# Binary 3x3 convolution after group norm: the first two blocks signed in one instruction, row-below copies reordered, two of them on GpSimd

### What is the reference?

```python
# x: (8, 32, 384, 384) float32, W: (32, 32, 3, 3) float32
def _gn(v, G=16, eps=1e-5):
    B_, C_, H_, W_ = v.shape
    g = v.reshape(B_, G, C_ // G, H_, W_)
    m = jnp.mean(g, axis=(2, 3, 4), keepdims=True)
    s = jnp.var(g, axis=(2, 3, 4), keepdims=True)
    return ((g - m) / jnp.sqrt(s + eps)).reshape(v.shape)

# ste_sign(t) has the value sign(t)
xb, wb = ste_sign(_gn(x)), ste_sign(W)
out = x + lax.conv_general_dilated(xb, wb, (1, 1), [(1, 1), (1, 1)],
                                   dimension_numbers=('NCHW', 'OIHW', 'NCHW'))
```

### What was edited?

Blocks 0 and 1 are signed by one instruction; the copies are still cut in pieces of 1, 1, 2, ... blocks, so signs and copies now have lists of their own. VectorE copies block 1's row 0 into block 0's window ahead of block 1's other rows. `LEADS` puts the row-below copies of the pieces up to block 15 behind more of the adds. The row-below copies of pieces 4 (blocks 6 and 7) and 6 (blocks 10 and 11) go to GpSimd, after its other copies of that piece. The waits follow.

```diff
@@ -21,7 +21,8 @@
 
 DMAS = (8, 32, 32, 8, 4, 4, 4, 2, 1, 1)
 LOADS = (8,) + (16,) * 4 + (8, 4, 4, 4, 2, 1, 1)
-SIGNS = (1, 1) + (2,) * 7 + (4,) * 20
+SIGNS = (2,) * 8 + (4,) * 20
+COPIES = (1, 1) + SIGNS[1:]
 ADDS = (1,) * 8 + (2,) * 43 + (1, 1)
 STORES = (1, 1) + (2,) * 15 + (4,) * 8 + (8,) * 3 + (2, 2, 2, 1, 1)
 
@@ -32,9 +33,10 @@
 
 DVE_ROWS = 3
 POOL_ROWS = 16
-
-
-LEADS = (1, 2, 0, 2) + (3,) * (len(ADDS) - 4)
+POOL_BELOW = (4, 6)
+
+
+LEADS = (1,) * 3 + (2,) * 8 + (3,) * (len(ADDS) - 11)
 
 
 WARM = {5: 4, 6: 5, 7: 4, 8: 4}
@@ -64,7 +66,7 @@
 def build(nc, x, weights, out):
     F32, BF16, FP8, I32 = mybir.dt.float32, mybir.dt.bfloat16, mybir.dt.float8e4, mybir.dt.int32
     ACT, ALU, AX = mybir.ActivationFunctionType, mybir.AluOpType, mybir.AxisListType
-    dmas, loads, signs = spans(DMAS), spans(LOADS), spans(SIGNS)
+    dmas, loads, signs, copies = spans(DMAS), spans(LOADS), spans(SIGNS), spans(COPIES)
     adds, stores = spans(ADDS), spans(STORES)
     early = len(loads) - LATE
     with ExitStack() as stack:
@@ -102,7 +104,7 @@
         signed = sem("signed")
         dve_rows, pool_rows, act_rows = sem("dve_rows"), sem("pool_rows"), sem("act_rows")
         pool_above = sem("pool_above")
-        below_copied = sem("below_copied")
+        below_copied, pool_below = sem("below_copied"), sem("pool_below")
         convolved, added, stored = sem("convolved"), sem("added"), sem("stored")
 
         in_blocks = image.rearrange("p (k w) -> p k w", w=W)
@@ -132,9 +134,13 @@
 
 
 
+        def is_signed(k):
+
+            return signed, next(s for s, (_, last) in enumerate(signs) if k < last) + 1
+
         def rows(i):
 
-            first, end = signs[i]
+            first, end = copies[i]
             return words_a[rows_012, first:end, data], words_b[rows_012, first:end, data]
 
         def above(i):
@@ -153,6 +159,12 @@
             if i < DVE_ROWS:
                 return dve_rows, i + 1
             return (pool_rows, i + 1 - DVE_ROWS) if i < POOL_ROWS else (act_rows, i + 1 - POOL_ROWS)
+
+        def below_is_copied(i):
+
+            if i in POOL_BELOW:
+                return pool_below, POOL_BELOW.index(i) + 1
+            return below_copied, i - sum(p < i for p in POOL_BELOW)
 
         block = stack.enter_context(nc.Block())
 
@@ -185,14 +197,14 @@
                                            ALU.is_gt, ALU.subtract).then_inc(weights_signed, 1)
 
             def copy_piece(i):
-                if i < DVE_ROWS:
-                    dve.wait_ge(signed, i + 1)
-                    nc.vector.tensor_copy(*rows(i)).then_inc(dve_rows, 1)
                 if i == 1:
 
                     dve.wait_ge(dve_rows, 1)
                     nc.vector.tensor_copy(*below(1)).then_inc(below_copied, 1)
-                elif i:
+                if i < DVE_ROWS:
+                    dve.wait_ge(*is_signed(copies[i][0]))
+                    nc.vector.tensor_copy(*rows(i)).then_inc(dve_rows, 1)
+                if i > 1 and i not in POOL_BELOW:
                     dve.wait_ge(*rows_are_copied(i - 1))
                     dve.wait_ge(*rows_are_copied(i))
                     if i == 2:
@@ -203,7 +215,7 @@
 
             piece = 0
             for g, (first, end) in enumerate(adds):
-                while piece < len(signs) and signs[piece][0] <= end + LEADS[g]:
+                while piece < len(copies) and copies[piece][0] <= end + LEADS[g]:
                     copy_piece(piece)
                     piece += 1
                 dve.wait_ge(convolved, g + 1)
@@ -236,9 +248,9 @@
                     first, end = signs[i]
                     nc.scalar.activation(slots_b[:, first:end, LEFT:PITCH], in_blocks[:, first:end],
                                          ACT.Sign, bias=minus_mean[:], saturate=False).then_inc(signed, 1)
-                if i > POOL_ROWS:
-                    act.wait_ge(signed, i)
-                    nc.scalar.copy(*rows(i - 1)).then_inc(act_rows, 1)
+                if i >= POOL_ROWS:
+                    act.wait_ge(*is_signed(copies[i][0]))
+                    nc.scalar.copy(*rows(i)).then_inc(act_rows, 1)
 
         @block.gpsimd
         def _(pool):
@@ -250,12 +262,16 @@
             pool.wait_ge(zeroed, 4)
             for i in range(len(signs)):
                 pool.wait_ge(signed, i + 1)
-                if DVE_ROWS <= i < POOL_ROWS:
-                    nc.gpsimd.tensor_copy(*rows(i)).then_inc(pool_rows, 1)
+                if DVE_ROWS <= i + 1 < POOL_ROWS:
+                    nc.gpsimd.tensor_copy(*rows(i + 1)).then_inc(pool_rows, 1)
                 nc.gpsimd.tensor_copy(*above(i)).then_inc(pool_above, 1)
+                if i + 1 in POOL_BELOW:
+                    pool.wait_ge(*rows_are_copied(i))
+                    pool.wait_ge(*rows_are_copied(i + 1))
+                    nc.gpsimd.tensor_copy(*below(i + 1)).then_inc(pool_below, 1)
 
             pool.wait_ge(pool_above, len(signs))
-            pool.wait_ge(*rows_are_copied(len(signs) - 1))
+            pool.wait_ge(*rows_are_copied(len(copies) - 1))
             nc.gpsimd.memset(words_b[row_0, BLOCKS - 1:BLOCKS, data], 0).then_inc(last_zeroed, 1)
 
         @block.tensor
@@ -285,17 +301,17 @@
 
                     pe.wait_ge(added, next(h for h, (_, last) in enumerate(adds) if end - BANKS <= last) + 1)
                 for k in range(first, end):
-                    piece = next(i for i, (_, last) in enumerate(signs) if k < last)
-                    if k == signs[piece][0]:
+                    piece = next(i for i, (_, last) in enumerate(copies) if k < last)
+                    if k == copies[piece][0]:
                         pe.wait_ge(*rows_are_copied(piece))
                         if piece:
-                            one_block = signs[piece][1] - k == 1
-                            pe.wait_ge(pool_above, piece if one_block else piece + 1)
-                            pe.wait_ge(below_copied, piece)
+                            highest = max(k - 1, copies[piece][1] - 2)
+                            pe.wait_ge(pool_above, next(s for s, (_, last) in enumerate(signs) if highest < last) + 1)
+                            pe.wait_ge(*below_is_copied(piece))
                     if k == BLOCKS - 1:
                         pe.wait_ge(last_zeroed, 1)
-                    elif k + 1 == signs[piece][1]:
-                        pe.wait_ge(below_copied, piece + 1)
+                    elif k + 1 == copies[piece][1]:
+                        pe.wait_ge(*below_is_copied(piece + 1))
                     for dx in range(TAPS):
                         for tile, window in enumerate((win_a, win_b)):
                             at = (tile * TAPS + dx) * TILE
```

### What did one profiled run look like?

How to read it: one execution, slowest core, us unless ns; L and a number is a source line. 1 busy time by engine, 2 the same in 40 slices (tenths; PEclk the granted TensorE clock), 3 DMA queues, 4 the chain that set the end, 5 groups by cost and what they waited for, 6 DMA issues and landing times.

```text
span 127.3 us, 1633 instructions; the slowest of 8 cores (125.2 to 127.3 us)
## 1 busy us (share of the span) xinstructions
PE 60.8 (48%) x622; PEld 37.2 (29%) x622; DVE 72.0 (57%) x97; ACT 61.8 (49%) x67; POOL 20.7 (16%) x51
## 2 busy tenths in 40 slices
PE   0001000000110000169789999999999999992000
PEld 0001000000110000145336556565666666661000
DVE  0031000009900009984659999999999999995000
ACT  4031000009700009964599999999999991000000
POOL 3000000000000000000038776633312321000000
PEclk9999999999999999999999999999999999999555
DMA  4999988979989969899203699999999999999971
GB/s 129 350 299 293 371 278 293 448 278 355 371 278 371 340 209 305 305 334 309 99 3 124 241 392 378 319 347 391 368 334 341 346 319 380 344 355 333 343 256 50
DMA packets 6343, 38.11 MB, mean 299 GB/s; under 512 B 704, under 2 KB 1600, under 8 KB 5440
## 3 DMA queue, kind: packets, MB, share of 16 engines
q1 hardware_dynamic: 6336, 38.01, 88.4%
HBM read 19.14 MB, written 18.87 MB: 299 GB/s over the span
## 4 chain that ended last, share of the span: by engine, by line
DVE 45%; DMA 36%; issue 3%; another core or an unknown queue 3%; ACT 2%; SPq 1%; DVEq 0%; PE 0%; POOL 0%
DMA matrix_and_image<-x_pieces 36%; DVE matrix_and_image L211 29%; DVE sums L178 10%; DVE win_b L201 6%; ACT win_b L237 2%; SPq L164 1%; DVEq L70 0%; PE psum L277 0%; POOL win_a L254 0%; ACT scaled_totals L227 0%; DVEq L197 0%
## 5 line engine op out<-in xcount | busy, mean ns | idle before, releaser
L303 PE MATMUL psum<-win_a,sign_weights 128*64 128x384 fp8e4 x288 | 49.0, 328 | 0.8 <-DVE win_b L201 0.5
L303 PE MATMUL psum<-win_b,sign_weights 128*64 128x384 fp8e4 x288 | 49.0, 328 | 0.0
L178 DVE TENSOR_REDUCE sums<-matrix_and_image 128x1 f32<-128x3072 f32 (+3 forms) x11 | 20.5, 1895 | 42.6 <-DMA matrix_and_image<-x_pieces 42.6
L211 DVE TENSOR_TENSOR matrix_and_image<-psum,matrix_and_image 128x768 f32<-128x768 f32 (+1 forms) x53 | 44.0, 864 | 0.0
L222 ACT ACTIVATE psum<-matrix_and_image 128x3072 f32<-128x3072 f32 (+3 forms) x11 | 17.3, 1571 | 42.3 <-DMA matrix_and_image<-x_pieces 41.9
L237 ACT ACTIVATE win_b<-matrix_and_image,minus_mean 128x1536 fp8e4<-128x1536 f32 (+2 forms) x29 | 37.4, 1346 | 0.0
L303 PEld LDWEIGHTS psum<-win_a,sign_weights 128*64 128x64 bf16 x288 | 29.5, 109 | 19.4 <-DVE win_b L201 6.3
L273 PE MATMUL psum<-sums,matrix_and_image 128*128 128x2 f32 x18 | 4.6, 323 | 53.0 <-DVE sums L178 53.0
L303 PEld LDWEIGHTS psum<-win_b,sign_weights 128*64 128x64 bf16 x288 | 29.5, 109 | 0.0
L255 POOL COPY win_a<-win_b 32x384 int32<-32x384 int32 (+3 forms) x29 | 13.6, 467 | 80.6 <-ACT win_b L237 79.9
L273 PEld LDWEIGHTS psum<-sums,matrix_and_image 128*128 128x128 f32 x18 | 4.4, 287 | 54.3 <-DVE sums L178 43.5
(11 more groups left out here) (13 smaller groups left out, 3.0 us busy)
## 6 DMA issues: line engine op xcount, KB each, us to landing
matrix_and_image<-x_pieces SPq DMA_DIRECT2D x2, 6144.0 KB, 36.6
out_rows<-matrix_and_image SPq DMA_DIRECT2D x18, 384.0 KB, 4.3
out_rows<-matrix_and_image SPq DMA_DIRECT2D x8, 768.0 KB, 6.6
out_rows<-matrix_and_image SPq DMA_DIRECT2D x3, 1536.0 KB, 9.6
matrix_and_image<-x_pieces SPq DMA_DIRECT2D x3, 768.0 KB, 54.5
matrix_and_image<-x_pieces SPq DMA_DIRECT2D x1, 1600.0 KB, 7.5
matrix_and_image<-x_pieces SPq DMA_DIRECT2D x1, 1536.0 KB, 50.4
out_rows<-matrix_and_image SPq DMA_DIRECT2D x4, 192.0 KB, 4.9
```

The lines of the kernel that those rows point to most:

```text
L178: nc.vector.tensor_reduce(total, part, AX.X, ALU.add).then_inc(dve_summed, 1)
L211: nc.vector.tensor_tensor(in_blocks[:, first:end], psum[:, bank:bank + end - first, 0:W], in_blocks[:, first:end], ALU.add).then_inc(added, 1)
L303: done = nc.tensor.matmul(psum[tile * TILE:(tile + 1) * TILE, k % BANKS, 0:W], sign_weights[:, at:at + TILE], window[:, start:start + W], ...
```

### How long did it take before?

| What | Before |
| --- | --- |
| Time, median of 3 runs | 127.8 us (126.88 to 128.06) |
| Span of the profiled execution, slowest core | 127.3 us |
| Spans of the 8 cores | 125.2 to 127.3 us |
| VectorE / ScalarE / TensorE / GpSimd busy | 72.0 / 61.8 / 60.8 / 20.7 us |
| HBM read and written by the core | 19.14 and 18.87 MB |
| L211, the 53 adds on VectorE | 44.0 us, 864 ns each |
| L201, 27 row-below copies on VectorE | 9.7 us, 358 ns each |
| L255, 29 row-above copies on GpSimd | 13.6 us, 467 ns each |
| First store issued / last add begun | 67.0 us / 115 us |

### What did the forecast say?

The store queue sets the end, after a starved stretch that VectorE feeds. Gains of 0.17 + 0.23 + 0.7 = 1.1 us at most, half taken off, give 0.5 us: 127.8 to 127.3 us, between 126.6 and 128.1.

### Faster or slower?

New time over old: 1.0106, so slower.

The changed kernel takes 128.81 us (median of 18 runs, 127.88 to 131.09), the kernel before 127.82 us beside it: ratio 1.0106, 95% interval 1.0083 to 1.013. It is 1.1% slower. The profiled execution took 129.01 us; its longest span is 126.9 us.

What follows compares the result with a forecast made beforehand.

Steps and rivals of the forecast that it cites:

- The merged sign: At the first signs: one sign of two blocks takes 0.83 us against 1.00, so everything from block 2 comes 0.17 us earlier.
- The wait and the two copies taken from VectorE: On VectorE: 0.23 us wait for GpSimd before the second add goes, and two row-below copies leave, 0.7 us in all.
- The step from VectorE to the end: VectorE, busy through 68 to 75 us, feeds the starved DMA engines; only filling that hole of 4.0 us moves the end.
- the starved stretch: From 66 to 75 us, ahead of the full store queue: DMA engines starve, leaving 4.0 us of transfer time unused.
- The way to the slower side: Late row-below copies at blocks 3, 5, 9: three 0.4 us waits starve stores 1.2 us, end 128.8; slower by over 1%: 0.05.

### Why was the prediction wrong?

It forecast 127.3 us, between 126.6 and 128.1, with 0.83 on no change beyond 1%; the kernel took 128.81 us, outside the range and on the side that had been given 0.05.

**The main cause.** The slowdown comes from two parts of the change together: the two row-below copies on GpSimd, and the new LEADS, which place the row-below copies up to block 15 behind more of the adds. With both, and blocks 0 and 1 signed by two instructions as before, the kernel still took 1.0111 of the time before (1.0057 to 1.0164); the changed kernel timed once more gave 1.0091. With the copies put back on VectorE and the new LEADS kept the ratio was 0.9981 (0.9939 to 1.0022) and, on another chip, 1.0023 (0.9983 to 1.0063). With the old LEADS and the GpSimd copies kept it was 0.9979 (0.9931 to 1.0027), but on one chip only, and the changed kernel was not timed there, so the part that LEADS has is less sure. The time is not lost on a compute engine: counted from the first sign, the start of ScalarE's first sign instruction, the last add ends 0.19 us earlier than before. It is lost on the even cores: in the second timing their mean span grows by 0.78 us where that of the odd ones grows by 0.07. In the profile of the changed kernel the odd cores end 61.0 to 61.9 us after the first sign and the even ones 62.9 to 64.2, all with the last add at 52.2: the difference lies in the stores that follow. On core 6 the DMA share there is 0.06 or 0.07 for three us, as much as one engine of 16 writing alone.

**What is not settled** is why those copies, with those LEADS, make the even cores end later. With two copies on GpSimd that nothing waited for the kernel took 0.54% longer (0.13% to 0.95%), which hints at the work there or at what it shifts. With the fifth store held back by 1.3 us the ratio stayed at 1.0107, but this also left more transfer time unused at the start. Nor is it settled that all of the loss lies in the drain, the time from the full DMA rate to the last store. Of four profiles of kernels with both parts, two show the even cores ending 2.3 and 2.4 us after the odd ones, counted from the first sign, and two 1.1 and 1.2, one of these in an execution of the changed kernel that took only 127.65 us; in the other, with two signs, the core that ended last had a DMA share of 0.60 over the 17 us from the first sign, against 0.65 to 0.68 on the cores of the kernel before, so its loss lies in part at the start. The first profile of the kernel before, of a long execution, has a drain of over 4 us on core 6 as well. Each profile is one execution, and the mean spans don't say where in the span the time goes.

**The merged sign**, one instruction for blocks 0 and 1, was forecast to bring 0.17 us. On VectorE it held: with the merged sign alone the first copy of four blocks and the last add stand 0.19 us earlier after the first sign than before. The first store is issued 3.01 us after it and not 3.07 (2.93 in the changed kernel). In time it brought more than forecast, a ratio of 0.9958 (0.9916 to 0.9999), or about 0.5 us; what the rest is stays open.

**The wait and the two copies taken from VectorE** were put at 0.23 + 0.7 us, and half of the whole sum was taken off. This step failed. They gave nothing: VectorE reached its first row-below copy of four blocks 9.65 us after the first sign in the changed kernel and in the one with the merged sign alone. VectorE, which had waited 0.23 us for GpSimd, now waits 0.35 + 0.31 + 0.20 us for TensorE. The two parts have opposite signs: the last add is 0.35 us earlier with the GpSimd copies and the old LEADS than in the changed kernel, and that of the changed kernel stands where it does with the merged sign alone, so the new LEADS cost what the copies bring.

**The step from VectorE to the end** failed most. It said that only what fills the starved stretch, in which the stores wait for finished blocks, moves the end. Its first part, that stores set the end, is right: no compute engine works in the last us. But with the copies back on VectorE the DMA share over the 17 us from the first sign fell from 0.67 to 0.63, which left 0.7 us more unused, and the last add came at 52.5 us, later than in any other kernel here; the time was level with the kernel before, where 0.7 us would be a ratio of 1.0055. The changed kernel with its add at 52.2 was 1% slower. What the even cores lost, 0.78 us, is larger than the 0.19 us that VectorE gained, and the forecast had no term for it.

**The way to the slower side** had the time right, 128.8 us, by luck, as its reason was wrong. It had TensorE starve for late row-below copies at blocks 3, 5 and 9, and the stores with it for 1.2 us. All of VectorE's waits for TensorE come to 0.9 us, and the adds still end earlier than before.

### What carries over to other kernels?

Where a kernel ends in a store queue that is full, look at the end of the stores as well: read each core's span from a common event, and the last us of the DMA share core by core, since the slowest of eight cores can move against the mean. Split a change of several parts before believing in it: here the part that was worth having, one sign for two blocks, was hidden under two others that together gave VectorE nothing and went with 1% more time. And one profile of each kernel can't carry a difference of 1%: span against span, these two had the wrong sign.

### What did the runs show of the hardware?

- The even cores end later than the odd ones in every kernel here: by 0.6 to 0.8 us in the mean for the kernel before, by 1.3 and 1.7 for the changed one.
- The stores of a core don't end on all its DMA engines at once. In the profile of the changed kernel core 6 wrote 22 to 26 GB/s for its last three us of stores, at a share of 0.06 or 0.07, against 360 in the last us at full rate.
- Two copies on GpSimd that no other instruction waits for, more than 50 us before the end, went with a time 0.54% (0.13% to 0.95%) above the kernel before; the last add moved by 0.2 us too, so the copies alone are not shown to be the cause.
- Unused transfer time ahead of a full store queue did not move the end by as much: 0.7 us more of it went with ratios of 0.9981 and 1.0023.
